# A gated recurrence with ternary feed-forward: loop written out, two VectorE operations of chunk 15 moved, fewer idle products in chunk 1

### What is the reference?

```python
# x, ctx: (32, 128, 256) f32.  D = 256, 16 heads of 16, d_ff = 1024
def layer1(q, k, v):                 # q = layernorm(x), k = v = ctx; scan over the 128 positions
    r = decay * r + kt * vt
    retained = (qt * r).reshape(B, D)
    inp = retained @ Wi.T + bi
    gate = sigmoid(inp @ Wg.T + bg)
    blended = gate * state + (1.0 - gate) * inp
    state = tanh(blended @ A.T + inp @ Bm.T)
    return state @ Wo.T + bo
x = x + tanh(g_xattn[0]) * layer1(layernorm(x), ctx, ctx)
# W1, W2 quantized to -1, 0, 1 around their mean magnitude
ffn = relu(layernorm(x) @ Wq1.T + b1) @ Wq2.T + b2
x = x + tanh(g_ffn[0]) * ffn
```

### Which lines change?

The loop is replaced by 16 bodies written out on each engine, with the same operations in each. In body 15 `finish` of chunk 12 moves from step 2 to the end of step 1, and `x1_apply` of chunk 14 from step 5 to step 4 (behind `hidden_low(ffn, 2)`). In body 1 `keep_warm(4)` is called in five steps and no longer in steps 0, 1 and 4.

```diff
-        HEAD, TAIL = 4, 4
-        BODIES = NC + 2
-        TURNS = (BODIES - HEAD - TAIL) // 2
-
-        def run(eng, body, first=None):
-            for n in range(HEAD):
+        def run(body, first=None):
+            for n in range(NC):
                 if n == 0 and first:
                     first()
                 else:
                     body((0, n))
-            with eng.Fori(0, TURNS) as i:
-                for u in range(2):
-                    body((i, HEAD + u))
-            for n in range(BODIES - TAIL, NC):
-                body((0, n))
...
                         if ffn:
                             hidden_low(ffn, 0)
+                        if peeled == NC - 1:
+                            finish(plus(c, -3))
                     if j == 2:
                         if project:
                             ret_low(project)
-                        if exists(plus(c, -3)):
+                        if exists(plus(c, -3)) and peeled != NC - 1:
                             finish(plus(c, -3))
                         if attend:
                             residual(attend)
...
+                    if attend and j == (4 if peeled == NC - 1 else 5):
+                        x1_apply(attend)
                     if j == 5:
-                        if attend:
-                            x1_apply(attend)
                         if ffn:
                             hidden_low(ffn, 3)
...
-                    if peeled == 1:
+                    if peeled == 1 and j in (2, 3, 5, 6, 7):
                         keep_warm(4)
```

More of the change, by code:

```diff
@@ L293, in body @@
                     store(plus(c, -3))
-            run(sp, body)
+            run(body)
             store((0, NC - 3))
@@ L385, in body @@
                                    accum_op=ALU.add).then_inc(bo_added[chain[1] % 2], 16)
-            run(pool, body)
+            run(body)
             for t in range(TILES):
@@ L606, in body @@
                         side_sign(SIGN_AT[peeled, j])
-            run(act, body, first)
+            run(body, first)
             end_state_high(1)
@@ L984, in body @@
                         ternary(TERNARY_AT[peeled, j])
-            run(dve, body, first)
+            run(body, first)
             end_state_low(1)
@@ L1284, in body @@
                                          stop=True).then_inc(pe_prep, 1)
-                    if peeled == 1:
+                    if peeled == 1 and j in (2, 3, 5, 6, 7):
                         keep_warm(4)
-            run(pe, body, first)
+            run(body, first)
             hidden_product(NEXT, 0)
```

### Where does the old version spend its time?

The page is one execution under the profiler, slowest core; times in us unless marked ns, Lnnn a source line. Parts: engine busy times, 40 slices in busy tenths (PEclk is TensorE's granted clock), DMA queues, the critical chain, the costliest instruction groups (busy, mean ns, idle before and its releaser), DMA issues. The chain is left out here.

```text
span 313.1 us, 10132 instructions
## 1 busy us (share of the span) xinstructions
PE 300.9 (96%) x3786; PEld 275.2 (88%) x3786; DVE 280.4 (90%) x805; ACT 238.7 (76%) x560; POOL 85.4 (27%) x147
## 2 busy tenths in 40 slices
PE   6989889999999999999999999999999999999995
PEld 4878777899999999999999999999999999997784
DVE  5988999999999999999999999999999998969763
ACT  4687657978877777868878777878788777757693
POOL 3543052131414123132314123132314130141330
PEclk9999999999999999999999999999999999999999
DMA  7933216142515344442515234343515124271321
GB/s 265 395 110 73 71 38 131 37 67 77 113 28 144 52 136 69 134 67 96 104 35 130 37 134 67 134 67 111 90 47 127 27 71 63 69 104 37 67 36 67
DMA packets 19543, 29.16 MB, mean 93 GB/s; under 512 B 1856, under 2 KB 10304, under 8 KB 19392
## 3 DMA queue, kind: packets, MB, share of 16 engines
q0 software_dynamic: 8720, 8.39, 18.9%
q1 hardware_dynamic: 10368, 19.93, 18.8%
q10 hardware_dynamic: 432, 0.53, 0.6%
HBM read 16.26 MB, written 4.19 MB: 65 GB/s over the span
## 5 line engine op out<-in xcount | busy, mean ns | idle before, releaser
L487 ACT ACTIVATE state<-pre_ps,sc 128x64 f32<-128x64 f32 x128 | 40.1, 313 | 45.9 <-PE pre_ps L1085 45.4
L477 ACT ACTIVATE hid<-hid_ps,b_s 128x256 f32<-128x256 f32 x120 | 50.3, 471 | 10.9 <-PE hid_ps L1124 9.3
L1124 PE MATMUL hid_ps<-xt_lo,w_q 128*128 128x256 f16 x240 | 55.5, 272 | 0.0
L1136 PE MATMUL y_ps<-w_q,h_lo 128*128 128x256 bf16 x240 | 55.5, 272 | 0.0
L1136 PE MATMUL y_ps<-w_q,h_hi 128*128 128x256 bf16 x240 | 55.5, 272 | 0.0
L1124 PE MATMUL hid_ps<-xt_hi,w_q 128*128 128x256 f16 x240 | 55.5, 272 | 0.0
L1079 PE MATMUL pre_ps<-m_hi,a_hi 128*128 128x32 f16 x508 | 42.6, 178 | 3.5 <-DVE m_hi L705 3.2
L756 DVE TENSOR_TENSOR h_lo<-hid,h_hi 128x512 f16<-128x512 f32 x60 | 41.3, 689 | 3.1 <-ACT h_hi L483 1.4
L1079 PEld LDWEIGHTS pre_ps<-m_hi,a_hi 128*128 128x128 f16 x508 | 33.7, 96 | 9.4 <-DVE m_hi L705 5.3
L1079 PE MATMUL pre_ps<-m_hi,a_lo 128*128 128x32 f16 x508 | 41.4, 176 | 0.0
L483 ACT CAST h_hi<-hid 128x512 f16<-128x512 f32 x60 | 37.1, 619 | 1.9
(11 more groups left out here) (183 smaller groups left out, 916.1 us busy)
## 6 DMA issues: line engine op xcount, KB each, us to landing
x_norm<-x_in SPq DMA_DIRECT2D x16, 256.0 KB, 2.7
cx<-ctx_in SPq DMA_DIRECT2D x16, 256.0 KB, 3.0
x_res<-x_in SPq DMA_DIRECT2D x16, 256.0 KB, 3.5
x_res<-bo_g POOLq DMA_DIRECT2D x16, 256.0 KB, 4.8
x<-b_g POOLq DMA_DIRECT2D x15, 256.0 KB, 3.8
y_out<-y SPq DMA_DIRECT2D x15, 256.0 KB, 2.0
w_raw<-w_in SPq DMA_DIRECT2D x2, 512.0 KB, 7.3
w_raw<-w_in SPq DMA_DIRECT2D x1, 1024.0 KB, 9.5
```

Source lines behind the costliest of these rows:

```text
L477: last = nc.scalar.activation(hid[:, p % 2, u, :], hid_ps[p % 2][:, u * N:(u + 1) * N], ACT.Relu, bias=b1_s[:, 2 * p + u:2 * p + u + 1], s ...
L487: nc.scalar.activation(state[:, q[1] % 2, :, step_cols(j)], pre_ps[q[1] % 2][:, :].rearrange("p (k n) -> p k n", k=K)[:, :, step_cols(j)], ...
L1124: last = nc.tensor.matmul(hid_ps[p % 2][:, u * N:(u + 1) * N], w1_q[:, k, cut], v[:, par, k, :], start=n == 0, stop=n == len(terms) - 1)
L1136: last = nc.tensor.matmul(y_ps[:, t * D:(t + 1) * D], h[:, f, t * P:(t + 1) * P], w2_q[:, f, :], start=f == 0 and t == 0 and h is h_hi, st ...
```

### How long did it take before?

| | |
|---|---|
| time, median of 3 runs | 315.02 us (314.94 to 315.17) |
| profiled execution, its own time | 315.06 us |
| its span | 313.1 us |
| TensorE (PE) busy | 300.9 us (96%), mean granted clock 0.998 |
| VectorE (DVE) busy | 280.4 us (90%) |
| ScalarE (ACT) busy | 238.7 us (76%) |
| GpSimd (POOL) busy | 85.4 us (27%) |
| ScalarE waits for TensorE ahead of the tanh | 45.4 us, 77 times |
| VectorE waits for the tanh | 7.2 us, 20 times |
| TensorE waits for VectorE's m_hi | 3.2 us, 5 times |

### Faster or slower?

Change in run time: -0.39%.

The kernel after takes 314.11 us (median of 16 runs, 313.84 to 315.55) against 315.14 us for the kernel before on the same chip (16 runs, 314.87 to 316.91). The ratio is 0.9961, 95% interval 0.9948 to 0.9974. The two profiled executions, 315.06 and 314.09 us with spans of 313.1 and 312.3 us and a mean clock of 0.998 both, are compared in what follows.

A forecast was written before the change was run, and what follows sets the result against it. The prediction took TensorE to bound the kernel nearly everywhere (300.9 of 313.1 us busy); 315.02 - 0.55 (loop) - 0.44 (idle products) + 0.12 (chunk 15) = 314.15 us, range 313.75 to 314.8 us.

The forecast's parts named there:

- the loop: Ten chunks of the five-turn loop, once written out, were to run like written-out chunk 3: minus 0.55 us.
- the idle products: Twelve go from steps 0, 1 and 4 of body 1; only those of step 4 were to count: minus 0.44 us.
- body 15: Two moved VectorE operations and a later ScalarE hidden pass in the last chunk were to cost plus 0.12 us.
- the branches: Branches at the loop's five turns were said to cost about 0.1 us each, 0.55 us in all with rounding.
- Written-out code: Chunk 3, already written out, shows no wait for code, so the other written-out chunks were expected to run like it.
- the y sum: In chunk 15, about 0.7 us leaves step 2 but now delays step 2 as much; the state's chain gets back.
- the normalisation: In chunk 15, about 0.65 us ahead of step 5's product of state and gate; most lost again in TensorE's step 6 wait.
- third hidden pass: In chunk 15, ScalarE's pass comes later and holds up a tanh a little; no size of its own given.

### Why was the prediction right, and where its reason was not?

The forecast was 314.15 us, from 0.55 us gained in the loop, 0.44 us in the idle products and 0.12 us lost in body 15. Measured were 314.11 us, and by the traces 0.64, 0.43 and 0.19 us. So it is in part luck that the time was met within 0.04 us: the loop gave 0.09 us more than forecast and body 15 took 0.07 us more, and the two errors cancel; and the largest term had a wrong cause.

- **The loop: right in size, wrong in cause.** The forecast compared body 3, which was written out already, at 17.39 us with 174.51 us for the ten bodies of the loop, and put the difference down to the branches, 0.1 us a turn. (These two figures give 0.61 us; the 0.55 us of the sum were taken with no reason for the rest.) The gain was 0.64 us: the ten bodies now last 173.87 us. But the branch is not what cost it. With the whole loop kept on all five engines and only two pairs of waits written in the other order, the ten bodies took 173.95 us. The cause is a register instruction that computes a count to wait for, and on which the wait ahead of it in the source hangs. Where that wait is the one that ends last, the work behind the instruction starts 0.09 to 0.10 us later than where the operation carries the late wait itself: the hidden pass of ScalarE 0.97 us after its tanh instead of 0.88 (first body of each turn), and VectorE's low part 0.87 us after its statistics instead of 0.77 (each body). On ScalarE the swap of the waits removed the delay (0.88 us in the loop). On VectorE it took away only 0.02 us (0.85 us), since there the late wait went to a wait-only instruction; the ten bodies still lost only 0.08 us, because the rest falls into slack (next point). That the register instruction by itself costs nothing is shown by the same 0.85 us with it and without it. With the loop on ScalarE and VectorE alone the ten bodies took 174.48 us, so the other three engines' loops cost 0.03 us.
- **Why the two pauses do not add up.** ScalarE's loop alone cost 0.09 us over ten bodies, that of the other four engines 0.32 us, both together 0.64 us. Both delays fall on the same row, VectorE's, ahead of step 4 of the state's chain, and that row has some 0.08 us to spare in each body. Counted from the first tanh of body 4, VectorE's low part of step 3 started at 6.96 us when written out and at 7.06 us with ScalarE in the loop, and step 4's tanh at 8.75 and 8.77 us; with both pauses it was 7.15 us and 8.86 us.
- **What a page makes of it.** The Trainium skill, Advanced Engine Details and Errata, Control Flow Timing, gives about 51 ns for a plain branch and about 108 ns for compare-and-branch. As an estimate from that page, one compare-and-branch a turn would cost 5 x 0.108 = 0.54 us if it stood on the critical row. The trace does not bear this out: with the branches in place and the waits swapped only 0.08 us was left. The same page's Sequencer Loop says that engine instructions are pushed into a queue, where they wait for their semaphores, and that others can be read and queued while a control instruction runs. A branch hidden behind queued work would fit the 0.08 us; no run here shows what was queued.
- **Written-out code did not stall.** The forecast took from body 3 that longer code would be there in time. It was: the ten bodies run at 17.387 us each, with 0.48 MB and 0.12 MB of instructions loaded on the two instruction queues instead of 0.25 and 0.07 MB.
- **The idle products: right in cause and size.** Of twelve, only the four of step 4 were said to count, 0.44 us; body 1 shortened by 0.43 us. With those of steps 0 and 1 put back, body 2 starts at 51.13 us against 51.11: TensorE waits for VectorE in their place, 0.45 us ahead of step 2 where it did not wait before, and ahead of step 4 1.01 us with the products gone and 1.00 us before.
- **Body 15: right direction, the cost put on the wrong move and mis-sized.** The forecast said that with the y sum moved ahead of step 2 the state's chain would get back to where it was, that most of the normalisation's delay of step 5 would be lost again in a later wait, and that ScalarE's third hidden pass would hold up a tanh a little, 0.12 us in all. With both moves put back body 15 was 0.18 us shorter. In the timeline of ScalarE after, the tanhs of steps 0, 3, 4 and 5 are at

```profile
278.62 0.32 ACT L479 ACTIVATE state<-pre_ps,sc 128x64 f32<-128x64 f32 x1 [0.84 <-PE pre_ps L1079]
...
285.55 0.31 ACT L479 ACTIVATE state<-pre_ps,sc 128x64 f32<-128x64 f32 x1
286.89 0.31 ACT L479 ACTIVATE state<-pre_ps,sc 128x64 f32<-128x64 f32 x1 [1.04 <-PE pre_ps L1079]
288.81 0.29 ACT L479 ACTIVATE state<-pre_ps,sc 128x64 f32<-128x64 f32 x1
```

  which from the first one is 6.93, 8.27 and 10.19 us; before it was 285.89, 287.71 and 289.63 less 279.63, or 6.26, 8.08 and 10.00 us. Step 3's tanh is 0.67 us late, held behind the third hidden pass as forecast; by step 4 it is 0.19 us, and it stays so: the chain does not get back to where it was. The normalisation adds nothing at step 5. With both moves VectorE's product of step 5 starts 9.08 us after the first tanh instead of 8.42, but step 5's tanh stands on ScalarE behind a hidden pass, its cast and the state's high part, which are no later for it. The 0.19 us is there at step 4's tanh (286.89 us), before the moved normalisation starts (287.05 us). So by the trace the cost is the y sum's; the two moves were not run one by one.

What stays open: the launches differ by 0.98 us in executions without a fall of the clock, and the spans of the profiled ones by 0.81 us. Some of it lies outside the span. The launch is on average 1.79 to 1.81 us longer than the span in the kernel after and in the variants that keep TensorE, GpSimd and SyncE written out (46 executions), and 1.87 to 1.92 us longer in the kernel before and in the two variants that have these engines in the loop (64 executions); only the single run with the idle products of steps 0 and 1 put back, 2.06 us, does not fit. What takes these 0.1 us is not shown. The rest is within what two executions of one kernel differ by (313.84 to 314.31 us for the 14 of after).

### What carries over to other kernels?

Where two waits stand ahead of one operation, look at the list of instructions for what carries the one that ends last. It should be the operation itself. If it is a register instruction of a loop, write the other wait ahead of it, or write the loop out, and then look at the list again: here the swap put ScalarE's late wait on its operation in the loop (0.88 us), but VectorE's on a wait-only instruction (0.85 us), and it made three written-out bodies 0.06, 0.06 and 0.13 us longer. An off-path pause is worth what it exceeds the slack of the row that it falls on, so two pauses that cost 0.09 and 0.32 us singly can cost 0.64 us together; undo them together as well as one by one. Read the price of a loop by comparing a written-out body of the same kernel with one inside it, but do not take the cause from that number.

### What did the runs show of the hardware?

The order of two waits ahead of one operation counts without a loop too, and the other way round than on ScalarE in the loop. In written-out bodies the wait written first hangs on the operation and the other on a wait-only instruction ahead of it. There ScalarE's hidden pass starts 0.88 us after the tanh with the late wait (TensorE's) first in the source, and 0.94 us with it last. On VectorE it is 0.77 us from statistics to low part with the wait for the statistics first, and 0.85 us with it last.

The start of body 1 is close to a fall of TensorE's clock. In the profiled run with ScalarE alone in the loop, TensorE was busy 0.24 of the 1.00 us ahead of step 4, and then the granted clock fell to half, the level of 1.2 GHz, and came back at 46 to 47 us. Its busy time by stretch (stretch, length, busy us and instructions of each engine, granted clock, DMA):

```profile
41.00:42.00 1.00, 0.24 (x3) 0.00 (x0) 0.96 (x5) 0.97 (x4) 0.86 (x4) 1.00 0.15 45
42.00:43.00 1.00, 0.72 (x14) 0.62 (x15) 0.96 (x5) 0.58 (x2) 0.80 (x2) 1.00 0.01 2
43.00:44.00 1.00, 1.00 (x7) 1.00 (x7) 0.93 (x5) 0.87 (x2) 0.00 (x0) 0.59 0.00 0
44.00:45.00 1.00, 1.00 (x7) 1.00 (x5) 1.00 (x3) 0.00 (x0) 0.00 (x0) 0.50 0.00 0
...
46.00:47.00 1.00, 1.00 (x10) 0.84 (x9) 0.81 (x4) 1.00 (x5) 1.00 (x2) 0.70 0.06 8
```

The tanh of step 4 was 0.14 us later than after the change, that of step 5 1.08 us: the fall cost 0.94 us. In the kernel after the same wait stands there (0.10 us busy in 41 to 42 us) and the clock held, and of the ten executions of the kernel with ScalarE alone in the loop three have a mean clock of 0.993 or 0.994 and seven one of 0.998 or more: the clock falls or not from one execution of a program to the next. With both VectorE moves put back it fell in six of ten, and the median of the ten lies 0.74 us above that of the other four. The Trainium skill, TensorE: Matmul & The Clock Gate, What's actually happening, says that the clock has just these two levels; the rows agree, since the values between them are stretches that hold both. The fall is not always in body 1: in the profiled run with both VectorE moves put back it lay at 8 to 12 us, ahead of the first tanh. These runs show no sign that fewer idle products in body 1 make falls commoner: 17 of 66 executions of the kernel after and of the variants that also lack them in steps 0, 1 and 4 had a mean clock of 0.995 or less, and 17 of 60 of the kernel before lay at 316.24 us or more (the clock is on record for 44 of the 60; in 13 of them it was 0.992 to 0.995, and these are the ones at 316.24 us or more).
